# Two scan stages of a fused layer kernel: the skip term `D*x` computed on VectorE and GpSimd in place of TensorE

### Which function is being tuned?

```python
def _ssd(dt, A, xh, Bm, Cm):
    def step(S, inp):
        S = S * dA_t[:, :, None, None] + (dt_t[:, :, None] * x_t)[..., None] * B_t[:, None, None, :]
        y = jnp.einsum('bhpn,bn->bhp', S, C_t)
        return (S, y)
...
xh = xBC[..., :D_INNER].reshape(Bsz, L, NHEADS, HEADDIM)
y = _ssd(dt, A, xh, Bm, Cm) + Dp[None, None, :, None] * xh
y = y.reshape(Bsz, L, D_INNER) * jax.nn.silu(z)
y = y * jax.lax.rsqrt(jnp.mean(y * y, -1, keepdims=True) + EPS) * norm_w
return y @ out_w.T
```

### What does the change do?

Each tile gets `x_skip`, the turned x times the head's D, made by VectorE between `xdt` and `xw`. GpSimd adds it to `y` once the part from the state is there. `outputs` waits for that sum. The diagonal products, and the 12 small VectorE operations that prepare their matrices in each mixer, go.

```diff
-                    for c in range(CC):
-                        for half in range(2):
-                            at = slice(half * HD, half * HD + HD)
-                            done(v.tensor_copy(skip_c[at, c:c + 1], rows[at, 2, 2 * c + half:2 * c + half + 1]))
-                    for c in range(CC):
-                        done(v.tensor_scalar(skip_d[:, c, :], env.ident[:], skip_c[:, c:c + 1], None, ALU.mult))
...
+                def add_skip(it):
+                    pool.wait_ge(tok.sem, tok.at(it.g, 2))
+                    pool.wait_ge(y_first.sem, y_first.at(it.q, it.s + 1))
+                    p.tensor_tensor(y[it.s][:], y[it.s][:], x_skip[it.s][:], ALU.add).then_inc(y_skip.sem, 1)
...
-                pipelined(pool, DEPTH, NT, 8, (11, fade_state), (12, root), *experts, (8, segments))
+                pipelined(pool, DEPTH, NT, 8, (11, fade_state), (11, add_skip), (12, root), *experts, (8, segments))
...
                     v.tensor_tensor(heads(xdt[it.s][:]), heads(pX), of_tile(dt, T), ALU.mult).then_inc(tok.sem, 1)
+                    dve.wait_ge(y_skip.sem, y_skip.at(it.g - 2))
+                    v.tensor_tensor(heads(x_skip[it.s][:]), heads(pX), rows[:, 2, :].unsqueeze(2).to_broadcast([P, NH, HD]), ALU.mult)
                     dve.wait_ge(added.sem, added.at(it.q - 2))
                     v.tensor_tensor(heads(xw[it.b][:]), heads(pX), of_tile(dt_fade, T), ALU.mult).then_inc(tok.sem, 1)
...
                 def outputs(it):
-                    dve.wait_ge(y_first.sem, y_first.at(it.q, it.s + 1))
+                    dve.wait_ge(y_skip.sem, y_skip.at(it.g))
                     dve.wait_ge(scan.sem, scan.at(it.g))
                     v.tensor_tensor(y[it.s][:], pY, y[it.s][:], ALU.add).then_inc(y_sum.sem, 1)
...
                 def scan_tile(it):
                     pe.wait_ge(y_first.sem, y_first.at(it.q))
                     pe.wait_ge(y_sum.sem, y_sum.at(it.g - 1))
-                    for c in range(CC):
-                        t_.matmul(pY[:, c * P:(c + 1) * P], xc[it.gp][:, c, it.b * P:(it.b + 1) * P], skip_d[:, c, :], start=(c == 0), stop=False)
                     pe.wait_ge(tok.sem, tok.at(it.g))
                     for h in range(NH):
-                        i = t_.matmul(pY[:, h * HD:(h + 1) * HD], mix[it.s][:, h, :], xdt[it.s][:, h * HD:(h + 1) * HD], start=False, stop=(h == NH - 1))
+                        i = t_.matmul(pY[:, h * HD:(h + 1) * HD], mix[it.s][:, h, :], xdt[it.s][:, h * HD:(h + 1) * HD], start=True, stop=True)
```

More of the change, by code:

```diff
@@ L1501, in mixer @@
         grow = sb("grow", [P, NT, NH]); dt_fade = sb("dt_fade", [P, NT, NH])
-        skip_c = sb("skip_c", [P, CC]); skip_d = sb("skip_d", [P, CC, P])
         upto = sb("upto", [P, P]); past_r = sb("past_r", [P, P], F32R)
@@ L1534, in mixer @@
         st_pool = Steps(sem("st_pool"), 1)
+        y_skip = Steps(sem("y_skip"), 1)
         y_first = Steps(sem("y_first"), 2); y_sum = Steps(sem("y_sum"), 1); y_gated = Steps(sem("y_gated"), 1); renewed = Steps(sem("renewed"), 1)
@@ L1689, in mixer @@
         b_tok = two("b_tok", [P, P]); xdt = two("xdt", [P, DI]); xw = [sb(f"xw{i}", [P, DI]) for i in range(BATCH)]
-        y = two("y", [P, DI]); yz = two("yz", [P, DI])
+        x_skip = two("x_skip", [P, DI]); y = two("y", [P, DI]); yz = two("yz", [P, DI])
         sq = sb("sq", [P, DI], BF16); ss = two("ss", [P, 1]); ms = two("ms", [P, 1]); rstd = two("rstd", [P, 1])
@@ L1800, in _ @@
                 experts = [(9, index), (10, gather)] if pick else [(9, place), (10, send)] if scatter else []
-                for stage in (seg_p, st_pool, ms_pool, indexed):
+                for stage in (seg_p, st_pool, ms_pool, indexed, y_skip):
                     stage.open(pool)
-                pipelined(pool, DEPTH, NT, 8, (11, fade_state), (12, root), *experts, (8, segments))
+                pipelined(pool, DEPTH, NT, 8, (11, fade_state), (11, add_skip), (12, root), *experts, (8, segments))
             @block.vector
```

### What did one profiled run look like?

How to read it: one execution, slowest core, us unless ns; L and a number is a source line. 1 busy time by engine, 2 the same in 40 slices (tenths; PEclk the granted TensorE clock), 3 DMA queues, 4 the chain that set the end, 5 groups by cost and what they waited for, 6 DMA issues and landing times. The chain is left out here.

```text
span 4657.8 us, 74607 instructions
## 1 busy us (share of the span) xinstructions
PE 3690.8 (79%) x21848; PEld 3125.3 (67%) x21848; DVE 2652.6 (57%) x5335; ACT 1770.4 (38%) x3219; POOL 2144.8 (46%) x1945
## 2 busy tenths in 40 slices
PE   5777740199999999999945279999997858999998
PEld 5676640088888888888834157777776746777776
DVE  6989971033333333333357757777763346777776
ACT  4555530033233223323301155555542325555553
POOL 4555536533333333433368234454445543545453
PEclk8888865599999999999955589999998989999999
DMA  4333314311111111111058322212214531111111
GB/s 133 112 116 114 118 48 145 121 53 36 46 58 41 45 55 43 46 45 42 21 175 252 98 63 67 66 62 69 66 40 151 161 118 47 55 54 54 54 54 33
DMA packets 256074, 369.92 MB, mean 79 GB/s; under 512 B 27632, under 2 KB 198384, under 8 KB 255680
## 3 DMA queue, kind: packets, MB, share of 16 engines
q1 hardware_dynamic: 235792, 313.30, 21.1%
q0 software_dynamic: 18432, 50.36, 3.5%
q10 hardware_dynamic: 1584, 3.15, 0.2%
HBM read 204.76 MB, written 161.94 MB: 79 GB/s over the span
## 5 line engine op out<-in xcount | busy, mean ns | idle before, releaser
L975 POOL TENSOR_TENSOR m_ht_lo<-m_act,m_ht_hi 128x492 fp32r<-128x492 f32 x320 | 399.7, 1249 | 905.8 <-DVE m_ht_hi L927 905.8
L1012 ACT ACTIVATE m_gate<-m_pG,m_gate_bias 128x492 f32<-128x492 f32 x320 | 215.2, 673 | 974.7 <-PE m_pG L1055 955.4
L933 DVE SCALAR_TENSOR_TENSOR m_prod<-m_pH,m_cols,m_gate 128x492 f32<-128x492 f32 x320 | 233.5, 730 | 582.0 <-ACT m_gate L1012 461.0
L1070 PE MATMUL m_pO<-m_w_hi,m_ht_hi 128*123 128x256 f32 x1280 | 369.7, 289 | 48.7 <-POOL m_ht_lo L975 47.5
L1070 PE MATMUL m_pO<-m_w_hi,m_ht_lo 128*123 128x256 f32 x1280 | 359.2, 281 | 0.0
L1070 PE MATMUL m_pO<-m_w_lo,m_ht_hi 128*123 128x256 f32 x1280 | 358.7, 280 | 0.0
L1753 POOL TENSOR_TENSOR mb_seg_hi<-mb_da_hi,mb_upto 128x1024 fp32r<-128x1024 f32 x64 | 121.0, 1890 | 413.4 <-DVE mb_yz L1859 370.3
L1753 POOL TENSOR_TENSOR mf_seg_hi<-mf_da_hi,mf_upto 128x1024 fp32r<-128x1024 f32 x64 | 120.9, 1889 | 403.9 <-DVE mf_yz L1859 364.1
L1070 PEld LDWEIGHTS m_pO<-m_w_hi,m_ht_hi 128*123 128x123 f32 x1280 | 235.1, 184 | 65.6 <-POOL m_ht_lo L975 63.9
L1055 PE MATMUL m_pG<-m_xt_lo,m_w_hi 128*128 128x492 f32 x640 | 251.6, 393 | 0.0
L1055 PE MATMUL m_pH<-m_xt_lo,m_w_hi 128*128 128x492 f32 x640 | 251.0, 392 | 0.0
(11 more groups left out here) (430 smaller groups left out, 11990.8 us busy)
## 6 DMA issues: line engine op xcount, KB each, us to landing
m_raw<-in_w_experts SPq DMA_DIRECT2D x32, 768.0 KB, 4.9
dram_buf<-zeros SPq DMA_DIRECT2D x32, 615.0 KB
m_x_in<-dram_buf SPq DMA_DIRECT2D x40, 492.0 KB
dram_out<-m_out SPq DMA_DIRECT2D x40, 492.0 KB
dram_xt<-c_xt SPq DMA_DIRECT2D x64, 256.0 KB, 2.8
mf_xt<-dram_xt SPq DMA_DIRECT2D x64, 256.0 KB
mb_xt<-dram_xt SPq DMA_DIRECT2D x64, 256.0 KB
dram_buf<-zeros SPq DMA_DIRECT2D x32, 320.0 KB
```

Of the source, the lines that this page charges most:

```text
L933: v.scalar_tensor_tensor(out=prod[hc % 2][:], in0=pH[hc % 2][:], scalar=cols[:, 0, bass.ds(e, 1), hc:hc + 1].rearrange("p o c -> p (o c)") ...
L975: p.tensor_tensor(ht[1][:, hc, :], act_f[hc % 2][:], ht[0][:, hc, :].bitcast(F32), ALU.subtract).then_inc(h_low.sem, 1)
L1012: a.activation(gate[hc % 2][:], pG[hc % 2][:], ACT.Identity, bias=gate_bias[u][:, hc:hc + 1]).then_inc(gated.sem, 1)
L1070: last = t_.matmul(pO[half][0:GP, t, :], ht[a][:, hc, sub * GP:(sub + 1) * GP], pj(b, u, hc), start=(n == 0), stop=(n == 3 * HC - 1))
```

### How long did it take before?

| what | value |
|---|---|
| median of 3 runs | 4651.51 us |
| profiled execution: own time / span | 4659.46 us / 4657.8 us |
| granted TensorE clock, mean | 0.894 |
| PE busy | 3690.8 us (79%) |
| DVE busy | 2652.6 us (57%) |
| ACT busy | 1770.4 us (38%) |
| POOL busy | 2144.8 us (46%) |

### What was predicted before the run?

The prediction took VectorE's loop to set most steps, TensorE only one in four. Backward +28 us, forward +10 us and 7 us given back made +31 us, about 4680 us, range 4632 to 4712.

### What happened to the run time?

The edit cost 1.7% of the run time.

| | before | after |
|---|---|---|
| median | 4648.86 us (4 runs, 4637.77 to 4653.57) | 4729.16 us (4 runs, 4719.91 to 4731.63) |
| ratio, 95% interval | 1 | 1.0171 (1.0159 to 1.0184) |
| span of the profiled execution | 4657.8 us | 4729.9 us |
| granted TensorE clock, mean of the span | 0.894 | 0.877 |

What follows compares the result with a forecast made beforehand.

Steps and rivals of the forecast that it cites:

- The shorter scan: TensorE's scan without the diagonal products, at most 1.16 us less per tile; no help in the backward mixer, where the expert's sum ends equally late.
- Together +31 us: Whole kernel: backward groups +28 us, forward groups +10 us, 24 preparing operations giving back 7 us; about 4680 us.
- The other side that it named: TensorE limits nearly all steps, VectorE's idle quarter swallows x_skip; 4570 us. Faster by over 0.5% got 0.18.
- VectorE's loop: Mixers: turned x, xdt to the taps on VectorE, copy, low part, next tile's x; x_skip adds 0.69 us inside.
- VectorE's 0.69 us: Cost of x_skip's fourth read of a 128x512 bank, priced from xdt; paid in full in three backward steps per group.
- the fourth, TensorE-bound one: The one step per group, before which xdt waited 1.31 us for TensorE; to gain about 0.3 us.
- GpSimd's sum: GpSimd's added sum, about 1.04 us; it has slack, and the sum is asked for some 3 us after its inputs.
- 0.4 us of VectorE's slack: Forward mixer, which has no expert sum: VectorE has some 0.4 us of slack, so about 0.3 us is paid.
- The preparing operations: The 24 operations preparing the diagonal matrices, priced as the 0.28 us product of a 128x128 tile; removal gives back 7 us.

### Why was the prediction wrong?

The change moves the skip term from TensorE's diagonal products to one more VectorE product and a GpSimd sum in each tile. The tiles go in groups of four, and a step is the time from one tile's first VectorE product (`xdt`) to the next one's. The prediction was 4680 us (+31), range 4632 to 4712; measured were 4729 (+80, ratio 1.0171). The direction was right, the size was not.

**The main cause is TensorE's clock.** Of the 80 us about 56 come back when one gap of TensorE is filled, and they are time at half clock that the kernel before did not have; some 11 us more of it stay in the backward mixer. The shorter scan and the later VectorE together widened one gap of TensorE, where it waits for the low part of the turned y, from 1.05 to 1.95 us in each group of the forward mixer. Behind it the granted clock fell from 2.4 to 1.2 GHz for some 6.8 us (a half-clock stretch), just where the longest, TensorE-bound step of the group begins, so that step took 16.4 us where it had taken 14.2. With six unused products put into that gap and nothing else changed, the forward mixer's clock returned from 0.94 to 1.00 and the kernel went from 4729 to 4673 us. Groups that have no half-clock stretch last the same with the gap open and filled (49.8 us backward), so no other effect of the filling is seen. This shows that idleness in this gap costs the clock. The gap's length alone does not decide: a backward group after the change had a gap of 1.96 us and kept 1.00. By what measure the chip judges it, these runs do not say.

**The step of the prediction that failed** is the sum itself, "Together +31 us": it added durations taken at full clock and had no term for the clock, which was 1.00 in the windows of both mixers before and 0.94 and 0.93 after. Taking work from an engine that was 92% busy changed the speed of the work that stayed. No term and no rival in the prediction stood for that. The other side that it named, VectorE's idle time swallowing the new product and the kernel reaching 4570, did not come.

**VectorE's loop: mechanism right, size too high.** The prediction held that VectorE's 0.69 us is paid in three of four steps of the backward mixer, and that the fourth, TensorE-bound one gains 0.3. With the clock at 1.00 (read in the kernel with the gap filled), the steps of a backward group went from 10.74 to 11.10 (they alternate), 13.9, 9.6 and 14.2 us to 11.3, 14.5, 10.2 and 13.9: +0.4, +0.6, +0.6 and -0.3, so +1.2 us for a group and not +1.77. One reason can be read in the trace: back to back, x_skip and its successor start 0.60 us apart, though each is listed with 0.68:

```profile
4262.87 0.68 DVE L1831 TENSOR_TENSOR mb_x_skip<-mb_bank,mb_rows 128x512 f32<-128x512 f32 x1
4263.47 0.68 DVE L1833 TENSOR_TENSOR mb_xw<-mb_bank,mb_dt_fade 128x512 f32<-128x512 f32 x1
```

In the forward mixer, which has no expert sum to hide TensorE's scan, the new product was to cost 0.3 us in three steps and the fourth to gain 0.3; at full clock they are +0.1, +0.2, +0.2 and -0.7, so nothing is left. Over 16 groups each, that is +19 us backward and about -2 forward, where the prediction had +28 and +10. With the gap filled the whole kernel is 0.47% (0.29 to 0.66) above before, about 22 us; but about 11 us of these are the half-clock stretches left in the backward mixer. So the loop's price at full clock is some 10 to 17 us.

**Neither half alone does the damage.** With VectorE's product alone the gap in the forward mixer was 1.3 us, the mixer kept its clock at 1.00 and took 3 us more. With the diagonal products gone alone the gap was 1.5 us and the clock 0.97, and the mixer took 16 us less. Both together gave a gap of 1.95 us, a clock of 0.94 and 35 us more. In the backward mixer VectorE's product alone already cost 30 us, of which four half-clock stretches (clock 0.98) are 13. That kernel as a whole took 4701 us, with single runs from 4683 to 4717, so its size is the least certain here.

**GpSimd's sum costs nothing**, as predicted. It was listed with 1.27 us, where the estimate was 1.04, and without it the kernel took 4729.5 us against 4729.2.

**What the removed products were worth.** With VectorE left as it was, taking them away gave 16 us, and 53 us once the same gap was filled. The prediction's own terms say about as much for this case: 0.4 us of VectorE's slack in three forward steps, 1.0 us in the TensorE-bound step of each mixer and nothing in three backward steps make 51 us over 16 groups each. With the gap filled, the three forward steps gained 0.4 to 0.5 us each, the TensorE-bound ones 0.9, and the three backward ones under 0.1. For this half of the change, then, the prediction's reading of which engine limits which step holds. The preparing operations, put at 7 us for both mixers, are not shown to be worth anything: without them the first forward xdt came 2.7 us earlier than before, but in the kernel with VectorE's product alone, which keeps them, it came 3.4 us earlier.

The Trainium skill bears on this in TensorE: Matmul & The Clock Gate, Part 1: The HAM clock gate: the low clock is the default state and activity releases it. The runs agree: with the diagonal products alone gone the forward mixer's clock was 0.97 for 1.00, and unused work in the changed kernel brought it back from 0.94 to 1.00. The same page of the Trainium skill, under A second HAM failure mode: psum-queue depth-cycling (HAM is the monitor that gates the clock), tells of a kernel whose short idle times between groups of matmuls let the clock swing between its two levels; the 1.95 us gap, with the clock at 0.51 behind it and 1.00 again 10 us later, is of that kind.

Left open: what brings the half-clock stretches that the backward mixer still has with this gap filled (0.97; three groups of 52.8 us or more among others of 49.8). Four of five begin right behind another gap, of 1.7 to 1.8 us, in which TensorE waits for ScalarE's decay and which was 0.7 us at most before; it was not filled, and in most groups it brought none. Nor do the runs say what makes one group lose the clock and the next one not.

### What carries over to other kernels?

Before work is taken from a TensorE that runs at full clock in steps with waits, look at its longest gaps and ask how much longer each becomes; a gap that grows in front of a TensorE-bound step can cost more than the work removed. Here it cost 40 us in the forward mixer alone. The first check on the result is the granted clock by stage, and unused products placed in a gap tell in one run what the clock takes there. An operation added to the engine that closes the loop should be priced by the distance between starts, in the steps where that engine sets the pace, and at the same clock on both sides.

### What did the runs show of the hardware?

- The granted clock can follow the schedule group by group: in the forward mixer after, every group has a half-clock stretch behind the same gap, in most for some 6.8 us and in 51.1 us a group; with the gap filled, groups take 48.2 us and have none (but for the first of the mixer, which has some in every kernel).
- In the forward mixer a gap of 1.05 or 1.3 us at that place cost no clock, one of 1.5 us brought a mostly short stretch in most groups, one of 1.95 us brought one in every group, and one of 0.61 us behind 1.50 us of unused products brought none. Other gaps of 1.2 to 1.4 us in the same group stayed and did no harm there.
- The length of the gap alone does not decide: with the diagonal products gone alone, the same gap in the backward mixer was 1.9 us, and about half of the groups kept the clock; with VectorE's product alone it was 1.7 us, and four groups of 15 lost it.
- More work for TensorE was faster: with 1 us of unused products in each tile the kernel took 4698 us instead of 4729.
